# Offset sampling without clipping: edge-repeated padding, far test on ScalarE, and one predicated-copy form for all passes

### Which function is being tuned?

```python
def _deform_offset(x, W_off):
    offsets = _conv2d_same(x, W_off).reshape(b * c, h * w, 2)
    grid = ...                                    # (row, column) of each pixel
    coords = offsets + grid[None]
    cy = jnp.clip(coords[..., 0], 0.0, h - 1)
    cx = jnp.clip(coords[..., 1], 0.0, w - 1)
    y0, y1, x0, x1 = floor(cy), ceil(cy), floor(cx), ceil(cx)
    ...                                           # bilinear mix of the four corners of the same channel
x_def = _deform_offset(_gn(x), W_off)
x = x + _conv2d_same(x_def, W_conv) + b_conv
```

### Which lines change?

- `zero_border` of the padded picture becomes `repeat_edges`, which copies the edge pixels outward. DVE waits for both halves first. PE no longer waits for `borders`, and `offset_bank` leaves out the columns and rows that would read the border.
- DVE no longer clips and no longer looks for the largest offset. ACT copies v and u from PSUM (after `off_mm`, and after `deformed`, the end of the tile before), and does the far test itself in `look_for_far`: absolute value over all four banks, then relu(|offset| - 2) with a running sum into `mx`, after the first `hy`. Only then is `off_read` given. PE's product for it and DVE's small reduction move behind place 0 and ahead of place 2.
- The `sample=True` form of the rows is gone. All passes use predicated copies.
- Within a row, the row weight now waits for the second predicated copy, which stands right in front of it, and the near product waits for the instruction right in front of it. The last addition waited for the one in front already.

```diff
-                zero_border(pad2_1, 2, PAD2)
-                ch.after()
-                v.nop().then_inc(borders, 1)
+                v.wait_ge(xn1_ready, 2)
+                repeat_edges(pad2_1, 2, PAD2)
...
                         def place(at):
+                            if at == 2:
+                                v.wait_ge(max_tr, t + 1)
+                                ch.own(ch.after().tensor_reduce(mxrow, ps[0:1, 7, GN:GN + 128], AX.X, ALU.max))
...
-                        ch.own(ch.after().tensor_tensor(two_rows(u_), off4[:, :, :, :, 0], ny4, ALU.max))
-                        ch.named(v.tensor_tensor(two_rows(v_), off4[:, :, :, :, 1], nx4, ALU.max), off_read, t + 2)
-                        ch.own(ch.after().scalar_tensor_tensor(out=u3, in0=ny_b, scalar=float(HW - 1), in1=u3, op0=ALU.add, op1=ALU.min))
-                        ch.named(ch.after().scalar_tensor_tensor(out=v3, in0=nx_b, scalar=float(HW - 1), in1=v3, op0=ALU.add, op1=ALU.min),
-                                 clipped, t + 1)
...
-                        ch.named(ch.after().tensor_reduce(mx, T[:, 0:2 * DN], AX.X, ALU.max, apply_absolute_value=True), u_max, t + 1)
                         place(0)
-                        v.wait_ge(max_tr, t + 1)
-                        ch.own(ch.after().tensor_reduce(mxrow, ps[0:1, 7, GN:GN + 128], AX.X, ALU.max))
...
+                            f_chosen = ch.own(v.copy_predicated(rows(f), rows(right_side).bitcast(I32), steps_x[:, ia:ia + DROWS, R + 1:R + 1 + HW]))
+                            n_chosen = ch.own(v.copy_predicated(rows(n), rows(right_side).bitcast(I32), steps_x[:, ia:ia + DROWS, R:R + HW]))
+                            if ia > 0:
+                                weighted_row = row_weight(ia - 1, ch.before)
+                            if ia == 0:
+                                v.wait_ge(parts_x, t + 1)
+                            f_part = ch.own(ch.at(f_chosen).tensor_tensor(f, far_w, f, ALU.mult))
+                            if ia > 1:
+                                accumulate(ia - 1, weighted_row)
+                            n_part = ch.own(ch.after().tensor_tensor(n, near_w, n, ALU.mult))
+                            f_whole = ch.own(ch.at(f_part).tensor_tensor(rows(f), rows(f), straight, ALU.add))
+                            whole = ch.own(ch.at(f_whole).tensor_tensor(n, n, f, ALU.add))
+                            place(ia + 1)
...
+                        act.wait_ge(off_mm, t + 1)
+                        act.wait_ge(deformed, t + 1)
+                        ch.own((ch.after(), nc.scalar.copy(four(v_), off_d[:, :, :, 1]))[1])
+                        ch.own(nc.scalar.copy(four(u_), off_d[:, :, :, 0]))
+                        def look_for_far():
+                            ch.after()
+                            ch.own(nc.scalar.activation(off, off, ACT.Abs))
+                            ch.after()
+                            ch.named(nc.scalar.activation(off, off, ACT.Relu, bias=taps[:, 2 * R + 2:2 * R + 3], accum_out=mx), off_read, t + 2)
...
+                            ch.named(nc.scalar.activation(hy[:, ia % 2], hy[:, ia % 2], ACT.Relu, bias=taps[:, 5:6], scale=-1.0), hats_y, t * 5 + (ia + 1))
+                            if ia == 0:
+                                look_for_far()
...
                 def offset_tile(e, j, following):
                     t = j + 6 * e
-                    pe.wait_ge(u_max, t + 1)
-                    pe.matmul(ps[0:1, 7, GN:GN + 128], mx, ident[:, :], start=True, stop=True).then_inc(max_tr, 1)
                     for at in range(6):
                         for gi, s in PLACES[tiles_groups[e]][at]:
                             steps_of(j + G_TAPS[e], (s,))
+                        if at == 0:
+                            pe.wait_ge(off_read, t + 2)
+                            pe.matmul(ps[0:1, 7, GN:GN + 128], mx, ident[:, :], start=True, stop=True).then_inc(max_tr, 1)
                         if at < 4 and following is not None:
-                            if at == 0:
-                                pe.wait_ge(off_read, t + 2)
                             offset_bank(*following, at)
```

More of the change, by code:

```diff
@@ L894, in _ @@
                         around = pad2_1[:, bass.ds(y0, DROWS + 2 * R), :]
[L895 to L896 removed]
+                        ch.named(ch.after().tensor_tensor(steps_x, around[:, :, 1:], around[:, :, :PAD2 - 1], ALU.subtract), steps_made, t + 1)
                         place(0)
[L898 removed]
@@ new lines, in _ @@
+                        ch.after()
+                        whole = weighted_row = None
+                        for ia in range(2 * R + 1):
+                            n, f = near_steps[ia % 2], far_steps[ia % 2]
+                            straight = pad2_1[:, bass.ds(y0 + ia, DROWS), R:R + HW]
+                            v.wait_ge(defaults, t * 5 + (ia + 1))
+                            v.nop().then_inc(defaults_seen, 1)
+                            f_chosen = ch.own(v.copy_predicated(rows(f), rows(right_side).bitcast(I32), steps_x[:, ia:ia + DROWS, R + 1:R + 1 + HW]))
[11 more added lines that the diff above has]
+                            place(ia + 1)
@@ new lines, in _ @@
+                        ch.after()
+                        ch.own(nc.scalar.activation(right_side, v_, ACT.Relu))
+                        ch.after()
+                        ch.own(nc.scalar.activation(right_side, right_side, ACT.Abs))
+                        default_neighbours(0)
+                        ch.own(nc.scalar.activation(near_w, v_, ACT.Abs))
+                        ch.after()
+                        ch.own(nc.scalar.activation(far_w, near_w, ACT.Relu, bias=taps[:, 3:4]))
+                        ch.own(nc.scalar.activation(near_w, near_w, ACT.Relu, bias=taps[:, 5:6], scale=-1.0))
@@ L1263, in _ @@
+                        ch.after()
+                        ch.named(nc.scalar.activation(near_w, near_w, ACT.Identity, bias=taps[:, 5:6], scale=-1.0), parts_x, t + 1)
+                        default_neighbours(1)
+                        for ia in range(2 * R + 1):
+                            if ia >= 2:
+                                place(ia - 2)
+                                default_neighbours(ia)
+                            act.wait_ge(hat_used, t * 5 + (ia + 1))
                             ch.after()
-                            ch.own(nc.scalar.activation(far_w, near_w, ACT.Relu, bias=taps[:, 3:4]))
```

176 lines of the change are left out of this document (51 added, 125 removed).

### What did one profiled run look like?

One profiled execution on the slowest core, in us unless ns is written; L12 is line 12 of the kernel. 1 busy time (PEld: TensorE's weight loads), 2 busy tenths in 40 slices (PEclk: granted clock), 3 DMA queues, 4 the chain that ended last, 5 costly groups with the idle time before them and its releaser, 6 DMA issues. The chain is left out here.

```text
span 9124.0 us, 81228 instructions
## 1 busy us (share of the span) xinstructions
PE 4956.5 (54%) x23346; PEld 2991.4 (33%) x23346; DVE 6478.7 (71%) x7381; ACT 2144.6 (24%) x3720; POOL 5591.5 (61%) x5206
## 2 busy tenths in 40 slices
PE   4555665656656555666656556566656552222222
PEld 3333223434433234434433234344433231111111
DVE  5699557789985767789985767789985754444444
ACT  1344232232322312222322312223212310000000
POOL 0000007767777757767777657767777667777776
PEclk7877787778878777778878777788877775555555
DMA  2000033332233543332233543332233533333333
GB/s 75 21 0 0 21 115 98 106 97 78 80 102 107 158 133 102 106 95 79 78 105 107 161 132 105 103 95 80 78 107 107 164 115 113 112 113 113 112 112 104
DMA packets 443180, 887.26 MB, mean 97 GB/s; under 512 B 119073, under 2 KB 268919, under 8 KB 439925
## 3 DMA queue, kind: packets, MB, share of 16 engines
q0 software_dynamic: 248832, 679.81, 25.4%
q1 hardware_dynamic: 190708, 129.65, 4.9%
q10 hardware_dynamic: 3456, 75.50, 2.0%
HBM read 763.04 MB, written 121.53 MB: 97 GB/s over the span
## 5 line engine op out<-in xcount | busy, mean ns | idle before, releaser
L655 POOL DMA_INDIRECT gathered_corners<-gather_table,metas x5184 | 5583.2, 1077 | 3510.9 <-issue 2855.1
L1409 PE MATMUL ps<-ident,sampled 128*128 128x128 f32 (+1 forms) x2160 | 482.8, 377 | 2393.8 <-DVE sampled L734 1271.7
L1165 ACT COPY sampled_by_channel<-ps 128x512 f32<-128x512 f32 x576 | 336.5, 584 | 3933.2 <-PE ps L1409 3131.4
L1481 PE MATMUL ps<-region,woff 128*128 (+1 forms) x3456 | 1192.2, 502 | 23.6 <-ACT region L1150 23.6
L1409 PEld LDWEIGHTS ps<-ident,sampled 128*128 128x128 f32 (+1 forms) x2160 | 320.4, 181 | 2612.3 <-issue 2085.7
L717 DVE TENSOR_TENSOR gathered_corners<-gathered_corners,ps 128x2304 f32<-128x2304 f32 x288 | 735.5, 2554 | 453.8 <-DMA gathered_corners<-gather_table,metas 445.1
L1481 PEld LDWEIGHTS ps<-region,woff 128*128 128x128 f32 x3456 | 670.3, 197 | 494.4 <-issue 50.6
L1406 PE MATMUL ps<-ident,weighted_corners 128*128 128x128 f32 (+1 forms) x2880 | 534.2, 366 | 526.2 <-DVE weighted_corners L715 526.2
L1393 PE MATMUL ps<-sampled_by_channel,w 128*64 128x256 f32 x2880 | 688.0, 462 | 0.0
L1406 PEld LDWEIGHTS ps<-ident,weighted_corners 128*128 128x128 f32 (+1 forms) x2880 | 475.6, 187 | 617.3 <-issue 453.5
L907 DVE TENSOR_TENSOR work<-work 128x768 f32<-128x768 f32 x720 | 664.1, 951 | 5.0
(11 more groups left out here) (229 smaller groups left out, 7941.8 us busy)
## 6 DMA issues: line engine op xcount, KB each, us to landing
gathered_corners<-gather_table,metas POOLq DMA_INDIRECT x5184
x_after_layer<-region ACTq DMA_DIRECT2D x8, 4608.0 KB, 13.2
gather_table<-tabst SPq DMA_DIRECT2D x192, 192.0 KB
region<-in_x_dram ACTq DMA_DIRECT2D x12, 1536.0 KB, 11.2
region<-x_after_layer ACTq DMA_DIRECT2D x4, 4608.0 KB, 14.8
res<-x_after_layer SPq DMA_DIRECT2D x144, 128.0 KB
out_dram<-ob SPq DMA_DIRECT2D x144, 128.0 KB
indices_and_weights<-region SPq DMA_DIRECT2D x16, 810.0 KB
```

Source lines behind the costliest of these rows:

```text
L655: pool.indirect_dma_start(out=G[:, s % NG, k, :], out_offset=None, in_=table, in_offset=bass.IndirectOffsetOnAxis(ap=idx[:, s * KK + k:s * ...
L1165: nc.scalar.copy(VT[:, i, 0:4, 128 * t2:128 * t2 + 128], ps[:, 5, :].rearrange("p (k n) -> p k n", k=4))
L1409: mm = pe.transpose(out_m, V[:, s % 2, 128 * m:min(128 * m + 128, KK * C)], ident[:, :])
L1481: mm = pe.matmul(ps[:, b, 0:RN], woff[:, e, k, :], conv_rhs(pad2_1, 2, j * 16 + 4 * b, k // 3 - 1, k % 3 - 1), start=k == 0, stop=k == KK - 1)
```

### How fast was the old version?

| | value |
|---|---|
| profiled execution | 9125.77 us |
| its span, first to last instruction | 9124.0 us |
| median of three runs | 9129.32 us |
| PE busy, share of the span | 4956.5 us, 54% |
| DVE busy | 6478.7 us, 71% |
| ACT busy | 2144.6 us, 24% |
| POOL busy | 5591.5 us, 61% |
| mean granted TensorE clock | 0.747 |

### Did it help?

New time over old: 0.9666, so faster.

The changed kernel takes 8824.76 us (median of four runs, 8820.57 to 8829.95), where the kernel before took 9129.71 beside it: a ratio of 0.9666, 95% interval 0.9649 to 0.9683. The forecast was 8845 us.

What follows compares the result with a forecast made beforehand. DVE bounds the kernel before; POOL's gathers were to bound the changed sampled tiles, at 57.0 us for most. 9125.8 - 277 (sampled tiles) - 5 (pass 0) = 8844, on the median's scale 8847, rounded to 8845 us; range 8760 to 8990.

Steps and rivals of the forecast that it cites:

- P = 57.2: Length in us of a sampled tile if POOL's 36 gathers set it and predicated copies hold them like products.
- 1.85 us per gather beside the rows: POOL's gathers beside DVE's row instructions: each takes two row instructions, 1.85 us with the 0.12 waits.
- term for the rest of the tile: POOL's gathers outside rows and steps_x: 1.25 us each, in what is left of a tile after 38.2 us.
- 20 us for five or six shorter tiles at the stage's start: Sampled stages: POOL, two buffers ahead, lets the first tiles run at about 55.5 us; 20 us less in all.
- Case 2: Rival: POOL keeps up as copies or the waits' short gaps let gathers through; tiles 54 to 55.5, 8800 us; chance 0.22.
- The waits: DVE's rows: nine new waits a tile for the instruction in front, 0.12 us each, 1.1 us a tile.
- The predicated copy beside a gather: Sampled rows: taken to hold a gather like a product, tile 57.2 us; 54.1 if it holds nothing up.
- case 4: Rival: each of ten predicated copies waits for the gather under way, 0.95 to 1.25 us; tile 67.7, 9250 us; chance 0.07.
- The rule weighed: Skill's inference that tensor_tensor leaves descriptor generation alone, rejected; by it 36 gathers need 45 us and POOL never bounds.
- The chain in front: ACT's work ahead of DVE's first row: predicated copies start at T + 5.0, far product at T + 8.4; pass 0 tile 45.3.
- PE's late turn: Sampled tile: PE's turn 1 ends at T + 31.4, step 2's L715 is there at T + 29.9; DVE waits 1.5 us.
- The small edits: repeat_edges, trimmed products, and steps_x and step 0 ahead of off_mm in tile 0 (up to 4 us a pass): taken at nothing.

Runs made afterwards that it cites:

- e10: The changed kernel with the near product's added wait taken away and the row weight's wait kept; 8778.1 us, 0.9625 of the time before.
- e1: The changed kernel without the two added waits of a row (row weight and near product wait as in pass 0 before); 9001.6 us.
- e2: The kernel before with predicated-copy rows in every pass, without the added waits and with clips, far test and border as before; 9126.5 us.
- e11: The changed kernel with the row weight's added wait taken away and the near product's wait kept; 8900.8 us.
- e3: The changed kernel with the old product rows put back in the sampled passes; 8967.1 us.
- e4: The changed kernel without ACT's two far-test instructions (a zero written for their sum), so off_read comes right behind the copies out of PSUM; 8837.1 us.
- e7: The changed kernel with four of nine gathers of a step cut from 128 rows to 16 in groups falling into the offset stages; 8801.7 us.
- e12: The changed kernel with three more waits in every row (far product, accumulation and far sum wait for the operation in front); 8842.3 us.
- e14: The kernel of e13 with one more wait a tile: the far product of row 0 waits for the copy in front; 8790.3 us.
- e13: The kernel of e10 with ACT announcing the far neighbour's weight by itself, one operation before the near one; 8811.3 us.

### Why was the prediction right, and where it was not?

**The bound.** "POOL takes DVE's place as the bound" holds: it waits 1.2 of 560 us, and 36 x 1.546 = 55.7 is the tile. The forecast was P = 57.2 (its own terms add up to 57.3), taken as 57.0; measured 56.0. The term that was too large is the 1.85 us per gather beside the rows. Tiles 2 to 11 of the three passes have 1.71 there, with the 0.30 in it, because in a row there are 0.94 or 0.95 ones between those of 1.40 to 1.72. The term for the rest of the tile was too small, 1.25 where 1.32 was measured, and gave part of it back. With 56.0 for 57.0 the sum's 36 x (64.15 - 57.0) becomes 36 x 8.15 = 293, and three passes measured 300. The 20 us for five or six shorter tiles at the stage's start are not there: tiles 2 to 6 of pass 1 have a mean of 56.0, tiles 7 to 11 one of 55.7. So a term that did not exist made up for more than half of a tile taken 1 us too long. Case 2 had tiles of 54 to 55.5 with a POOL that keeps up; e10 comes to 55.0 with POOL still the bound (it waits for DVE 0.9 us in 560).

**The waits, the step that failed.** The prediction costed them as DVE time alone, 9 x 0.12 = 1.1 us, and let them count beside the row instructions only as 0.12 more. In pass 0 the sum was short but of the right kind: 1.67 us, since a row weight that waits behind a predicated copy costs 0.26 (1.06 / 4; the timeline has DVE idle for 0.26 before L902 at 428.58) and only the near product 0.12 (0.61 / 5). The Trainium skill (VectorE: DVE Perf Modes, The DRAIN you can't avoid) has the semaphore cost nothing extra between chained instructions; pass 0 of e1, e10 and e11 differs from it. In the sampled passes, though, the sign was wrong: without the waits the change loses 177 of its 305 us, and its predicated copies gain nothing (e2). Case 2 named "the short gaps of the waits" as what could let gathers through, and gave it as a chance rather than as a condition. The number came out because the changed kernel happens to have the gaps, which the prediction had only put down as a cost: to that extent it was luck. A forecast of e1 by the same steps, 8776 or 8808 us, was 190 to 225 too low.

**The predicated copy beside a gather**, which no row of before showed: taken to hold like a product. Its own duration was as foreseen, 1036 ns in passes 1 to 3 with gathers beside it against 1037 in pass 0 without (1045 before), so case 4, in which it waits for the gather, is out. Its effect on a gather has two sizes: with a gap behind it the gather takes up to 1.8 us, with seven exceptions of 2.3 to 2.4 in the three stages; without one up to 6.3 (e1, e2). The prediction's upper bound left the second out.

**The rule weighed.** Gathers of 1.40 to 1.72 beside the rows, and of 0.95 elsewhere, speak again for the contention and against the inference that tensor_tensor leaves descriptor generation alone (the Trainium skill, SBUF — State Buffer, Who interferes with whom). In e1 one stands beside a run of five tensor_tensor for 4.98 us; but since such runs without copies in front hold none so long (e3), that is no evidence on tensor_tensor alone.

**The chain in front.** Foreseen were the copies at T + 5.0 and the far product at T + 8.4. They come at 4.86 and 7.57 in the tile above, and at 4.10 and 7.47 in pass 0, because ACT's copies out of PSUM start before DVE's `steps_x` (0.7 us in pass 1: 2175.76 against 2176.44), which the prediction didn't count. So pass 0 is 44.67 and not 45.3: 0.9 gained in front, 0.6 lost to the waits (its row is 7.54 us, 433.58 to 441.12, against 7.2 + 0.24), and 0.3 because the 35.4 us were read from the first tile of pass 0, whose idle time at the end is 1.76 us where later tiles have 1.47. Pass 0 gained 10 us, not 5.

**ACT and PE.** The far test took 1.44 and 1.51 (foreseen 1.55 to 1.7), the small product came at T + 14.0 (15), and PE's late turn shows: 13.8 us of waits in ten tiles, 1.4 a tile, where 1.5 was foreseen. It is on no path that decides (e4). DVE's own chain is 55.9 - 3.0 = 52.9 us, against 53.8 foreseen.

**The small edits** cost nothing that shows: `repeat_edges` lies in front of the 23 us wait for the first banks. That `steps_x` moves ahead of the banks gains nothing either, as argued, since ACT's chain follows the banks.

What stays open is why a gather is held so long behind predicated copies and not in product rows, which before and in e3 run eleven products long without a gap, while gathers beside them take mostly 1.4 to 1.7 us and none in the stage over 2.0. The runs show the condition and the release, not the mechanism. Nor was it measured how short a sampled tile could be with POOL relieved, since e7's smaller gathers hardly relieved it.

### What carries over to other kernels?

Before costing an edit of one engine, ask what its instruction stream does to the engine beside it: the shorter chain of predicated copies bought nothing (a ratio of 1.0009) until two waits a row were put among them (0.9788), since the mean gather fell from 1.49 to 1.29 us. When another engine becomes the bound, turn the whole account round to it (36 x 1.546 us is the tile), and price every wait in both: e10 with one added wait a row beats two (changed), five (e12) and none (e1). An idle time that looks free, as the 0.7 us for ACT in row 0, may be what lets the other engine through (in e14 that was worth 0.3 us a tile), so remove it in a run of its own.

### What did the runs show of the hardware?

A gather (an indirect DMA issued by GpSimd, 0.95 us by itself) that starts within an unbroken run of VectorE instructions behind predicated copies of 128x768 was held for 3.2 to 5.0 us, or up to 6.3 when it started under the copies, and ended 0.8 us after the start of the first VectorE instruction that waited for the one in front. So did all of e1, e2 and e11 in the three passes, and all but one in e13. With a gap right behind the copies it took 0.95 to 1.8, and 2.3 to 2.4 seven times in the 1306 of the changed kernel's three stages. Beside products alone, up to eleven in a row, it took mostly 1.4 to 1.7 and at most 2.0 (before, e3).

A wait for the operation in front cost 0.12 us between two products and 0.26 behind a predicated copy (pass 0 of e10 and e11). An indirect gather of 16 rows, where nothing held it, took GpSimd 0.85 to 0.87 us, one of 128 rows 0.95: an eighth of the rows, a tenth less time.
